# A second graph's table from raw rows, the experts' input behind it, and the scores in two halves of the nodes

**Profile.** One profiled execution on the slowest core, in us unless ns is written; L12 is line 12 of the kernel. 1 busy time (PEld: TensorE's weight loads), 2 busy tenths in 40 slices (PEclk: granted clock), 3 DMA queues, 4 the chain that ended last, 5 costly groups with the idle time before them and its releaser, 6 DMA issues.

```text
span 1338.8 us, 21551 instructions
## 1 busy us (share of the span) xinstructions
PE 1039.2 (78%) x4523; PEld 694.4 (52%) x4523; DVE 815.3 (61%) x2641; ACT 786.6 (59%) x1896; POOL 760.3 (57%) x811
## 2 busy tenths in 40 slices
PE   1486988758888888676766777899999999998306
PEld 0263655426667667453433343657666675667305
DVE  6999989486878777788778775811020303104448
ACT  4477999926776775599998894423342324334004
POOL 2140000265777777777777774077777777777430
PEclk9997888767777877889899987889999999999558
DMA  4020000223555555333333335412121121212932
GB/s 137 4 95 6 0 0 0 78 87 126 192 181 173 195 178 172 106 103 105 105 106 104 105 106 82 125 25 57 42 57 41 44 54 40 56 41 56 365 124 96
DMA packets 73334, 126.13 MB, mean 94 GB/s; under 512 B 20700, under 2 KB 51234, under 8 KB 73298
## 3 DMA queue, kind: packets, MB, share of 16 engines
q0 software_dynamic: 31728, 64.95, 18.3%
q1 hardware_dynamic: 38428, 57.60, 12.6%
q10 hardware_dynamic: 3142, 3.20, 0.7%
HBM read 102.19 MB, written 23.49 MB: 94 GB/s over the span
## 4 chain that ended last, share of the span: by engine, by line
POOL 25%; PE 20%; DMA 16%; issue 14%; DVE 14%; ACT 7%; ACTq 1%; DVEq 1%; SPq 0%; POOLq 0%
POOL big_g L569 21%; DMA big_m<-h_rows,region 13%; PE bank L1013 10%; PE bank L1042 3%; POOL big_m L555 3%; PE bank L954 3%; PE bank L976 2%; DVE big_w L1180 2%; ACT big_m L687 2%; POOL big_m L581 2%; ACT big_g L714 1%; DVE big_g L1424 1%; DVE xs L1375 1%; ACT big_t L758 1%; PE bank L897 1%
## 5 line engine op out<-in xcount | busy, mean ns | idle before, releaser
L555 POOL DMA_INDIRECT big_m<-h_rows,region x440 | 422.0, 959 | 298.5 <-issue 218.9
L1013 PE MATMUL bank<-big_m 128*128 128x256 f32 x880 | 324.5, 492 | 123.0 <-DMA big_m<-h_rows,region 87.0
L569 POOL DMA_INDIRECT big_g<-gat_rows,src_sorted x281 | 280.9, 1000 | 132.9 <-issue 85.3
L1013 PEld LDWEIGHTS bank<-big_m 128*128 128x128 f32 x880 | 182.3, 237 | 238.7 <-issue 109.2
L1375 DVE TENSOR_TENSOR xs<-xs,bank 128x256 f32 x440 | 182.7, 415 | 124.4 <-PE bank L1013 100.1
L1087 PE MATMUL bank<-big_w,big_h 128*128 128x256 f32 x800 | 185.2, 379 | 1.8 <-ACT big_y L786 1.8
L1078 PE MATMUL bank<-big_t,big_w 128*128 (+1 forms) x448 | 178.5, 555 | 0.6 <-DVEq L1556 0.6
L1087 PEld LDWEIGHTS bank<-big_w,big_h 128*128 128x128 f32 x800 | 145.6, 190 | 35.7 <-issue 8.6
L1597 DVE TENSOR_TENSOR big_g<-big_g,region 128x752 f32<-128x752 f32 (+2 forms) x6 | 5.6, 940 | 201.5 <-ACT region L792 201.5
L1078 PEld LDWEIGHTS bank<-big_t,big_w 128*128 128x128 f32 x448 | 80.1, 193 | 88.2 <-issue 84.1
L777 ACT ACTIVATE big_h<-bank,b_sb 128x512 f32<-128x512 f32 (+1 forms) x112 | 70.9, 641 | 89.9 <-PE bank L1078 89.0
(11 more groups left out here) (376 smaller groups left out, 1517.5 us busy)
## 6 DMA issues: line engine op xcount, KB each, us to landing
big_t<-gat_key_rows SPq DMA_DIRECT2D x24, 768.0 KB, 4.7
expert_rows<-big_y SPq DMA_DIRECT2D x24, 512.0 KB, 3.0
big_m<-h_rows,region POOLq DMA_INDIRECT x440
big_g<-gat_rows,src_sorted POOLq DMA_INDIRECT x281, 2.4
big_w<-in_L_ffn_W SPq DMA_DIRECT2D x8, 512.0 KB, 7.7
big_g<-expert_rows SPq DMA_DIRECT2D x7, 512.0 KB, 13.8
h_rows<-big_y SPq DMA_DIRECT2D x25, 128.0 KB, 1.7
xs<-in_x ACTq DMA_DIRECT2D x1, 3072.0 KB
```

Of the source, the lines that this page charges most:

```text
L555: pool.indirect_dma_start(rows[:, k % slots, :], None, table, bass.IndirectOffsetOnAxis(ap=numbers[:, k:k + 1], axis=0)).then_inc(landed[k ...
L569: pool.indirect_dma_start(GT[:, k, :], None, gat_dram, bass.IndirectOffsetOnAxis(ap=src_sorted[:, k:k + 1], axis=0)).then_inc(gat_in[sum(k ...
L1013: nc.tensor.matmul(agg_bank(u), S1[:, u, :], msgs[:, u, :], start=True, stop=True).then_inc(S["slots_free"], 1)
```

**Timings so far.**

| what | us |
|---|---|
| time, median of 3 runs | 1339.61 (1335.62 to 1339.92) |
| profiled execution, its own time | 1340.79 |
| its span | 1338.8 |
| mean granted TensorE clock | 0.864 |
| TensorE busy | 1039.2 |
| VectorE busy | 815.3 |
| ScalarE busy | 786.6 |
| GpSimd busy | 760.3 |
| sums of the first graph complete | 833.5 |
| table sent | 866.65 |
| first gather of table rows issued | 871.82 |
| first product of the experts | 873.97 |
| experts' last rows copied | 1235.78 |
| last gathered rows landed, first use | 1241.64 |
| gathers of sums, first and last issued | 1256.06, 1286.14 |
| last combination on VectorE ends | 1333.33 |

**Reference program.**

```python
x = x + gnn(layernorm(x), W, bias, src, dst, edge_weight)
xn = layernorm(x)                         # (x - m) / sqrt(v + 1e-5)
# inside the expert layer, M = 3125 rows
h = (xn @ W_gat).reshape(M, 4, 4)         # 16 columns; a_src and a_dst add 4 + 4 columns
e = leaky_relu(a_src[src] + a_dst[dst])   # on each edge of the second graph
alpha = softmax of e over the edges of one node
agg = segment_sum(h[src] * alpha) + b_gat
scores = layernorm(agg).mean over heads   # 4 scores of a node
w = softmax(top 2 of the scores)
out = sum over experts of g[e] * (gelu(xn @ W1[e] + b1[e]) @ W2[e] + b2[e])
x = x + out
```

**Change tried.** The raw rows `xs` are transposed (TensorE), copied to `xT` (ScalarE), projected (TensorE) and taken to the end of `GT` (ScalarE), while VectorE takes mean and deviation. Three operations of VectorE on 25 tiles then turn the 24 raw columns into those of normalized rows: the raw product times the inverse deviation, plus the negative scaled mean times the column sums of `W_gat`, which TensorE makes early, beside the first graph. The table is sent then. The normalized rows are made, transposed and copied to `xT` for the experts behind it, in a second pass. The 40 unread products of TensorE (2 x 20) go. At the end scores and gates are made in two parts, of 13 and 12 tiles, each as soon as its sums have landed; TensorE combines the 13 tiles of the first part, VectorE the 12 of the second. Three small operations on the way to the scores are merged.

```diff
     Y_EARLY, Y_GT, DIAGS = 1, 7, 4
-    PE_TILES = [t for t in range(NT) if t * 9 // NT != (t + 1) * 9 // NT]
+    NODE_PARTS = (range(0, 13), range(13, NT))
+    PE_TILES = [t for t in NODE_PARTS[0]]
...
         GT, _ = part(big_g, 0, [C2G, ROW])
+        raw_rows = GT[:, C2 - NT:C2, :]
...
-        LN_PARTS = (range(0, 8), range(8, NT))
-        TAKE_LAG = 2
-        WARM = 20
+        ROOT_AT = 20
...
-        sums_in = sem("sums_in")
+        sums_in = [sem(f"sums_in{n}") for n in range(len(NODE_PARTS))]
...
-            sp.wait_ge(S["proj_taken_b"], NT)
+            sp.wait_ge(S["table_ready"], 1)
             sp.dma_start(gat_dram.rearrange("(t p) r -> p t r", p=P), GT[:, 0:NT, :]).then_inc(S["table_sent"], 16)
...
                 pool.indirect_dma_start(node_sums[:, t, :], None, sums_dram,
-                                        bass.IndirectOffsetOnAxis(ap=endpos[:, t:t + 1], axis=0)).then_inc(sums_in, 16)
+                                        bass.IndirectOffsetOnAxis(ap=endpos[:, t:t + 1], axis=0)).then_inc(sums_in[int(t in NODE_PARTS[1])], 16)
...
         def ln_b_act(act):
 
+            def copy_raw(t):
+                act.wait_ge(S["raw_T"], t + 1)
+                nc.scalar.activation(xT[:, :, t * P:(t + 1) * P], turned_b(t).rearrange("p (k n) -> p k n", k=KD), ACT.Copy
+                                     ).then_inc(S["raw_copied"], 1)
+
+            def take(t):
+                act.wait_ge(S["proj_mm_b"], t + 1)
+                nc.scalar.activation(raw_rows[:, t, :], projected_b(t), ACT.Copy).then_inc(S["proj_taken_b"], 1)
+
             def apply(t):
                 if t >= T5:
                     act.wait_ge(S["xn_T_b"], t - T5 + 1)
                 nc.scalar.activation(xn[:, t % T5, :], xs[:, t, :], ACT.Identity, scale=rstd[:, 3, t:t + 1],
                                      bias=mv[:, t, 0:1]).then_inc(S["xn_ready_b"], 1)
 
-            for n, tiles in enumerate(LN_PARTS):
-                act.wait_ge(S["var_b"], n + 1)
-                nc.scalar.activation(rstd[:, 1, tiles[0]:tiles[-1] + 1], rstd[:, 0, tiles[0]:tiles[-1] + 1], ACT.Sqrt).then_inc(S["std_b"], 1)
-                act.wait_ge(S["scale_b"], n + 1)
-                for t in tiles:
-                    apply(t)
+            for t in range(NT + 2):
+                if t < NT:
+                    copy_raw(t)
+                if t > 1:
+                    take(t - 2)
+                if t == ROOT_AT:
+                    act.wait_ge(S["var_b"], 1)
+                    nc.scalar.activation(rstd[:, 1, :], rstd[:, 0, :], ACT.Sqrt).then_inc(S["std_b"], 1)
+            act.wait_ge(S["scale_b"], 1)
+            for t in range(NT):
+                apply(t)
...
-            exponentials(len(ENDS) + 2, node_exp[:, :, 0:2 * HEADS])
-
-            act.wait_ge(S["var_c"], 1)
-            nc.scalar.activation(pair[:, 1, :], pair[:, 0, :], ACT.Sqrt).then_inc(S["std_c"], 1)
-            act.wait_ge(S["wexp_in"], 1)
-            nc.scalar.activation(gate[:, :, :], gate[:, :, :], ACT.Exp).then_inc(S["wexp_out"], 1)
-
-            for s in range(2):
-                act.wait_ge(y_stored[s], 16 * (EX // 2) * (NBLK + 1))
-            act.wait_ge(S["gate_ready"], 1)
+            def part_of(n):
+                return slice(NODE_PARTS[n][0], NODE_PARTS[n][-1] + 1)
+
+            def joined_exp(n):
+                exponentials(len(ENDS) + 2 + n, node_exp[:, part_of(n), 0:2 * HEADS])
+
+            def score_root(n):
+                act.wait_ge(S["var_c"], n + 1)
+                nc.scalar.activation(pair[:, 1, part_of(n)], pair[:, 0, part_of(n)], ACT.Sqrt).then_inc(S["std_c"], 1)
+
+            def gate_exp(n):
+                act.wait_ge(S["wexp_in"], n + 1)
+                nc.scalar.activation(gate[:, :, part_of(n)], gate[:, :, part_of(n)], ACT.Exp).then_inc(S["wexp_out"], 1)
...
-            for n in range(len(PE_TILES) + 1):
+            joined_exp(0)
+            score_root(0)
+            gate_exp(0)
+            for s in range(2):
+                act.wait_ge(y_stored[s], 16 * (EX // 2) * (NBLK + 1))
+            act.wait_ge(S["gate_ready"], 1)
+            gate_diagonals(0)
+            gate_diagonals(1)
+            joined_exp(1)
+            for n in range(2, len(PE_TILES) + 1):
                 if n < len(PE_TILES):
                     gate_diagonals(n)
-                if n:
-                    combined_leaves(n - 1)
+                combined_leaves(n - 2)
+                if n == 3:
+                    score_root(1)
+                if n == 5:
+                    gate_exp(1)
+            combined_leaves(len(PE_TILES) - 1)
...
         def ln_b_pe(pe):
 
-            def transpose(t):
-                pe.wait_ge(S["xn_ready_b"], t + 1)
-                if t >= 4:
-                    pe.wait_ge(S["xT_done"], t - 3)
+            def transpose(t, rows):
                 for k in range(KD):
-                    last = nc.tensor.transpose(turned_b(t)[:, k * P:(k + 1) * P], xn[:, t % T5, k * P:(k + 1) * P], ident[:, :])
-                last.then_inc(S["xn_T_b"], 1)
+                    last = nc.tensor.transpose(turned_b(t)[:, k * P:(k + 1) * P], rows[:, k * P:(k + 1) * P], ident[:, :])
+                return last
 
             def project(t):
-                pe.wait_ge(S["xT_done"], t + 1)
+                pe.wait_ge(S["raw_copied"], t + 1)
                 if t >= 4:
                     pe.wait_ge(S["proj_taken_b"], t - 3)
                 for k in range(KD):
                     last = nc.tensor.matmul(projected_b(t), xT[:, k, t * P:(t + 1) * P], wgat_sb[:, k, :], start=(k == 0), stop=(k == KD - 1))
                 last.then_inc(S["proj_mm_b"], 1)
 
-            def unread_products(nth):
-                for n in range(WARM):
-                    last = nc.tensor.matmul(bank[7][:, 0:512], ident_h[:, :], iota16[:, :], start=True, stop=True)
-                last.then_inc(S["warm_mm"], 1)
-                pe.wait_ge(S["warm_mm"], nth)
-
-            unread_products(1)
             for t in range(NT + 2):
-                if t == len(LN_PARTS[0]):
-                    pe.wait_ge(S["proj_taken_b"], 4)
-                    unread_products(2)
                 if t < NT:
-                    transpose(t)
+                    if t >= 4:
+                        pe.wait_ge(S["raw_copied"], t - 3)
+                    transpose(t, xs[:, t, :]).then_inc(S["raw_T"], 1)
                 if t > 1:
                     project(t - 2)
+            pe.wait_ge(S["raw_copied"], NT)
+            for t in range(NT):
+                pe.wait_ge(S["xn_ready_b"], t + 1)
+                if t >= 4:
+                    pe.wait_ge(S["xT_done"], t - 3)
+                transpose(t, xn[:, t % T5, :]).then_inc(S["xn_T_b"], 1)
             pe.wait_ge(S["proj_taken_b"], NT)
...
+            pe.wait_ge(S["wgat_ready"], 1)
+            for k in range(KD):
+                last = nc.tensor.matmul(bank[2][:, 0:ROW], ones[:, :], wgat_sb[:, k, :], start=(k == 0), stop=(k == KD - 1))
+            last.then_inc(S["wgat_sum_mm"], 1)
             pe.wait_ge(S["places_ready"], 1)
...
+            dve.wait_ge(S["wgat_sum_mm"], 1)
+            steps.done(V.tensor_copy(wgat_sum[:, :], bank[2][:, 0:ROW]))
             dve.nop().then_inc(S["places_ready"], 1)
...
-            def gather_stats(t):
+            for t in range(NT):
                 steps.mark(V.bn_stats(stats[:, t, :], xs[:, t, :]))
-
-            def scale_part(n):
-                tiles = LN_PARTS[n]
-                part_of = slice(tiles[0], tiles[-1] + 1)
-                steps.wait()
-                for t in tiles:
-                    steps.mark(V.bn_aggr(mv[:, t, :], stats[:, t, :]))
-                steps.wait()
-                inverse_deviation(rstd[:, :, part_of], mv[:, part_of, 1], "b", n + 1)
-                V.scalar_tensor_tensor(mv[:, part_of, 0], mv[:, part_of, 0], -1.0, rstd[:, 3, part_of], ALU.mult, ALU.mult).then_inc(S["scale_b"], 1)
-
-            def copy_turned(t):
+            steps.wait()
+            for t in range(NT):
+                steps.mark(V.bn_aggr(mv[:, t, :], stats[:, t, :]))
+            steps.wait()
+            inverse_deviation(rstd, mv[:, :, 1], "b")
+            steps.done(V.scalar_tensor_tensor(mv[:, :, 0], mv[:, :, 0], -1.0, rstd[:, 3, :], ALU.mult, ALU.mult))
+            dve.nop().then_inc(S["scale_b"], 1)
+            rows_of = GT[:, 0:NT, :]
+
+            def of_tile(v):
+                return v.unsqueeze(2).to_broadcast([P, NT, ROW])
+
+            steps.mark(V.tensor_tensor(rows_of, of_tile(mv[:, :, 0]), wgat_sum[:, :].unsqueeze(1).to_broadcast([P, NT, ROW]), ALU.mult))
+            dve.wait_ge(S["proj_taken_b"], NT)
+            steps.done(V.tensor_tensor(raw_rows, raw_rows, of_tile(rstd[:, 3, :]), ALU.mult))
+            V.tensor_tensor(rows_of, rows_of, raw_rows, ALU.add).then_inc(S["table_ready"], 1)
+            dve.wait_ge(S["proj_mm_b"], NT)
+            for t in range(NT):
                 dve.wait_ge(S["xn_T_b"], t + 1)
```

(136 more changed lines are left out.)

**Effect.** The kernel needs nearly the same time, 0.31% more.

The changed kernel took 1342.88 us (median of 9 runs, 1341.46 to 1344.76), the kernel before, timed beside it, 1339.61 us (9 runs, 1334.99 to 1341.42). The ratio is 1.0031, with a 95% interval of 1.0018 to 1.0043: slower by 0.3%. The spans of the two profiled executions are 1338.8 and 1342.7 us, and the 3.9 us between them are what the traces have to account for.

What follows compares the result with a forecast made beforehand. The prediction took the experts' end to bound the stage before the stored sums, and VectorE's combination the kernel's end. Sums 2 us later, scores 1 us and combination 6.3 us saved: -5.3 us, so 1334 us, range 1327 to 1346.

Steps and rivals of the forecast that it cites:

- the pace of the raw pass: Between the first graph's sums and the experts: about 0.7 us a tile on ScalarE and TensorE, after some slow tiles.
- the way to the other side: TensorE may stay at its lower clock in both passes: experts some 18 us late, about 1347 us; slower: chance 0.20.
- The table was to leave 8 us earlier: Before the experts: the shorter raw pass lets the table leave about 8 us before the old 866.65 us.
- The second pass: Before the experts: 25 normalized tiles at 0.5 to 0.6 us each, added behind the table.
- The experts were to start 5 us later: Experts' first product: about 5 us later, at 879 us, because of the added second pass.
- The experts' end, not the gathers: Stage up to the stored sums: the experts' end sets its end and moves by the same 5 us.
- some 3 us won back in the sixth block: Sixth block: finds its gathered rows there, winning back some 3 us; net, sums stored about 2 us later.
- The new end was to save 7.3 us: Scores, gates and combination: about 1 us from the halved scores, 6.3 us from VectorE's 12 tiles instead of 16.
- the first half's scores fit beneath the remaining gathers: At the end: the first half's scores are hidden by remaining gathers; the second half's take about 15 us plus some 3.
- The forecast's sign: Whole kernel: faster, by 5.3 us; chance of faster by over 0.3% 0.62, within 0.3% 0.18, slower 0.20.

**Why the prediction was wrong.**

**The step that failed** is the pace of the raw pass. The forecast gave it about 0.7 us a tile after some slow tiles at first. It took 1.17 us a tile almost from its start to its end, because TensorE was granted 0.50 of its clock from about 836 us on, for 28.5 of the pass's 29.5 us. This is the main cause of the slower kernel: with 20 unread products of 512 columns put back in front of the pass, and nothing else changed, the clock is 1.00, a tile takes 0.62 us, and the kernel is 0.33% faster than the one before instead of 0.31% slower. The kernel before had such products twice, and the change took both away.

The forecast did name this, but only as the way to the other side, with a chance of one in five. It read it from products 0.43 us apart "at first" in the kernel before, and concluded that TensorE starts the stage at its lower clock. That reading was not right: the first set of products began at 1.00 (834.50 to 835.50 us), was at 0.50 when its products were 0.43 us apart (836.20 to 839.20), and at 1.00 again behind that. Ahead of the fall TensorE had worked with pauses, busy for 2.77 of 4.50 us (830.00 to 834.50), in the changed kernel for 3.14. The raw pass of the changed kernel began alike, at 1.00, and fell at the same place; the difference is that it did not come up again.

The low level is not an effect of idle time in the pass. By the profile TensorE was busy for 28.32 of the 28.50 us from 836.10 to 864.60, and stayed at 0.50; the unread products raised the clock within their 6.16 us. Why the one raises it and the other does not, no run shows. The Trainium skill, TensorE: Matmul & The Clock Gate, section "What's actually happening", says that the gate lets through either half or all of the pulses. The rows agree: the long stretches stand at 0.50 or 1.00, and the values between (0.56 and 0.52 in the changed kernel) belong to stretches in which it changed.

**What followed from it, term by term.**

- The table was to leave 8 us earlier. It left 0.35 us earlier (866.30 against 866.65), and 7.65 us earlier with the clock raised (859.00).
- The second pass was to take 0.5 to 0.6 us a tile. It took 0.50 (12.39 us for 25): right, and at either clock, since ScalarE set its pace.
- The experts were to start 5 us later. They started 11.37 us later (885.34 against 873.97); with the clock raised, 4.07 later. The term was nearly right for the clock that was assumed.
- The experts' end, not the gathers, was to set the end of this stage, with some 3 us won back in the sixth block. Both held: VectorE's wait for the exponential that stands behind the experts rose from 11.01 to 22.16 us, and of 10.97 us 3.56 were won back. The sums' gathers began 7.4 us later, not 2, because the experts' end was 11 us late and not 5. With the table held back by 11.4 us the last gather came 17.5 us later and the gathers of the sums only 5.8, since the gathers had some 14 us of slack to use up first.
- The new end was to save 7.3 us. It saved 3.5 (79.2 us against 82.7). The part from the second half's scores to VectorE's last combination came out as forecast: 36.9 us (17.8 of scores and 19.1 of combination, 1298.77 to 1335.66) where scores and combination had taken 44.8 (1288.49 to 1333.33), 7.9 less. Two things were left out. VectorE began the second half 2.9 us later after the first gather of sums than it had begun all scores before (35.30 against 32.43 us), for the first half's rows were used 5.5 us after the thirteenth gather was issued, where the last gather's had taken 2.35 before (1286.14 to 1288.49), and its scores ended behind the second half's data. So the step that the first half's scores fit beneath the remaining gathers failed too. Beside that thirteenth gather the DMA moved 393 GB/s, mostly the experts' rows on their way back, beside the last gather of the kernel before 11 GB/s; that this traffic is what held its rows up is read from the traces and was not tried. And the last outputs came 1.6 us later behind VectorE (7.0 us to the end of the span, against 5.5): SyncE sends the tiles in their order, TensorE's thirteenth was copied at 1332.43, and the 12 of VectorE, the first of them done at 1319.83, were all issued behind it. This, too, is read from the trace and was not tried.

**The sum.** The forecast was 2 - 7.3 = -5.3 us; the profiles show 7.4 - 3.5 = +3.9. The new order in front of the experts alone, with the end of the kernel before, measured +0.45%, the new end alone -0.33%, and together they measured +0.31%. The plain sum of the two is +0.12%; by the ends of their intervals it can lie between -0.14 and +0.37%, so no third effect is needed and none is excluded. The forecast's sign failed with the first of the two. The way to a slower kernel that it named was the right one; it put the experts 18 us late and the time at 1347 us, and they came 11.4 us late at 1342.9. It priced both passes at the lower clock, and only the raw pass paid: the second kept 0.49 us a tile below and above 870.5 us, where the clock rose from 0.50 to 1.00, as ScalarE made its rows without a gap. The range given held the measured time, but only through its slow end.

**The shorter way to the table was worth nothing either way.** With the clock raised the table left 7.65 us earlier than before, and the kernel was no faster than with the new end alone (ratio 0.9967 both): the gathers were no longer what the stage waited for. VectorE waited 19.67 us for the exponential there, and not at all for the last gathered rows; the experts' start, 4.07 us later, cost about what the 3.13 us of that wait gave back.

**What to carry to other kernels.**

Products that nobody reads may be what holds a stage's pace: before they are taken out, look at the granted clock of the stretches behind them, and price the new stage at the lower clock, not at the pace it had beside them. When a transfer is brought forward, follow the stage to the wait that ends last; here an exponential that ScalarE gave only in the experts' last tokens made 7 us of earlier table worth nothing. And a tail split in two, which gained 0.33% here, may gain more where the first part's data are there early and the engine that is done first may send first; here neither held.

**What the runs showed that was not expected.**

- TensorE stayed at 0.50 of its clock through 28.5 us in which the records show it busy for 28.3, transposing and projecting in turn, and was granted 1.00 in the pass behind it (from about 870.5 us), which held transposes alone and was busy for 6.23 of 7.30 us.
- Behind twenty unread products in 6.16 us the whole raw pass ran at 1.00, from 841 to 858 us, busy for 8.90 of its first 9.00. In the kernel before the same set raised the clock too, but it fell again at about 846 us, behind a stretch in which TensorE waited for VectorE and was busy for 3.35 of 3.90 us (841.90 to 845.80).
- A gather on GpSimd that took 0.94 us elsewhere took 5.02 us beside VectorE's scans of two inputs (1242.15 to 1248.51 us, with the table held back), and so it did in the kernel before (from 1234.32 us). The gather ahead of it, beside the same scans, took only 1.10 us (1242.91). The Trainium skill, SBUF — State Buffer, section "SBUF: two separate sides", says that GpSimd and VectorE share a pair of ports, which the one that holds it keeps for a whole instruction. The rows agree only in that the long gather ends behind the last scan, at 1249.34; it outlasts some thirteen scans of 0.32 us each, and which port was held, no run here shows.
